# Key/value weight sums kept in HBM, and context sums of the first layer on VectorE

**Trace summary.** One profiled execution on the slowest core, in us unless ns is written; L12 is line 12 of the kernel. 1 busy time (PEld: TensorE's weight loads), 2 busy tenths in 40 slices (PEclk: granted clock), 3 DMA queues, 4 the chain that ended last, 5 costly groups with the idle time before them and its releaser, 6 DMA issues.

```text
span 1475.4 us, 23905 instructions
## 1 busy us (share of the span) xinstructions
PE 1422.9 (96%) x7942; PEld 1197.8 (81%) x7942; DVE 1014.3 (69%) x1834; ACT 844.1 (57%) x1476; POOL 408.9 (28%) x569
## 2 busy tenths in 40 slices
PE   9898999988999999999999999999899999999998
PEld 6776888876888888789777788888688888877887
DVE  7977777877666667668668665566655655677766
ACT  5655666655555556646447455556555555673443
POOL 3636544532322223005135222223222222101000
PEclk9999999998999999999999999999999999999999
DMA  7454544562434344346244433345333434442242
GB/s 272 143 209 170 192 146 164 193 217 95 129 122 130 121 141 143 114 179 214 82 173 165 146 126 124 125 134 173 100 125 126 128 121 149 138 151 94 97 162 99
DMA packets 65518, 215.14 MB, mean 146 GB/s; under 512 B 16976, under 2 KB 21840, under 8 KB 58160
## 3 DMA queue, kind: packets, MB, share of 16 engines
q1 hardware_dynamic: 65424, 213.95, 42.4%
HBM read 180.76 MB, written 33.16 MB: 145 GB/s over the span
## 4 chain that ended last, share of the span: by engine, by line
PE 80%; DVE 9%; issue 4%; ACT 4%; DMA 2%; POOL 2%; SPq 0%; DVEq 0%; POOLq 0%; ACTq 0%
PE g_kbanks L54 12%; PE g_kbanks L56 11%; PE g_kbanks L55 11%; PE g_pobanks L1755 7%; PE g_vbank L54 5%; PE g_vbank L55 5%; PE g_vbank L56 5%; PE g_ktbank L1767 4%; PE g_pobanks L1741 3%; PE g_sbank L1723 3%; PE g_sbank L54 2%; PE g_sbank L55 2%; PE g_sbank L56 2%; PE g_pobanks L54 1%; DVE c_wkv_r L215 1%
## 5 line engine op out<-in xcount | busy, mean ns | idle before, releaser
L54 PE MATMUL g_kbanks<-c_wkv_r,c_cT_r 128*128 128x512 f32 x768 | 313.5, 408 | 13.5 <-ACT c0a_keep L1947 5.9
L56 PE MATMUL g_kbanks<-c_wkv_r,c_cT_r 128*128 128x512 f32 x768 | 303.9, 396 | 0.0
L55 PE MATMUL g_kbanks<-c_wkv_r,c_cT_r 128*128 128x512 f32 x768 | 303.3, 395 | 0.0
L54 PEld LDWEIGHTS g_kbanks<-c_wkv_r,c_cT_r 128*128 128x128 f32 x768 | 145.6, 190 | 45.9 <-DVE c_wkv_r L215 5.7
L56 PEld LDWEIGHTS g_kbanks<-c_wkv_r,c_cT_r 128*128 128x128 f32 x768 | 145.2, 189 | 33.3
L55 PEld LDWEIGHTS g_kbanks<-c_wkv_r,c_cT_r 128*128 128x128 f32 x768 | 145.7, 190 | 27.2
L1635 POOL TENSOR_TENSOR c1a_ms<-c1a_ss,c_const 128x4 f32<-128x4 f32 x64 | 12.9, 201 | 349.5 <-DVE c1a_ss L2062 349.5
L54 PE MATMUL g_vbank<-c_wkv_r,c_cT_r 128*128 128x512 f32 x256 | 101.4, 396 | 0.9 <-DVE c1a_v L2114 0.9
L55 PE MATMUL g_vbank<-c_wkv_r,c_cT_r 128*128 128x512 f32 x256 | 100.9, 394 | 0.0
L56 PE MATMUL g_vbank<-c_wkv_r,c_cT_r 128*128 128x512 f32 x256 | 100.6, 393 | 0.0
L1635 POOL TENSOR_TENSOR c0a_ms<-c0a_ss,c_const 128x4 f32<-128x4 f32 x64 | 12.8, 201 | 305.9 <-DVE c0a_ss L2062 305.7
(11 more groups left out here) (541 smaller groups left out, 3830.7 us busy)
## 6 DMA issues: line engine op xcount, KB each, us to landing
c_cT_r<-ctx_split_dram SPq DMA_DIRECT2D x48, 1024.0 KB, 5.5
c_cT_r<-ctx_split_dram SPq DMA_DIRECT2D x48, 768.0 KB, 4.7
ctx_split_dram<-c_cT_r SPq DMA_DIRECT2D x16, 1792.0 KB, 7.0
c_wkv<-in_l_wo SPq DMA_DIRECT2D x16, 1024.0 KB, 4.9
g_stage<-in_l_wq SPq DMA_DIRECT2D x15, 1024.0 KB, 5.0
e_stage<-in_e_w SPq DMA_DIRECT2D x20, 768.0 KB, 4.2
c_wkv<-in_l_wkv SPq DMA_DIRECT2D x16, 512.0 KB, 6.4
c_cT<-in_ctx SPq DMA_DIRECT2D x32, 256.0 KB, 3.1
```

The source lines that it names most:

```text
L54: nc.tensor.matmul(out, a[0], b[1], start=start, stop=False, skip_group_check=reopen)
L55: nc.tensor.matmul(out, a[0], b[0], start=False, stop=False, skip_group_check=reopen)
L56: return nc.tensor.matmul(out, a[1], b[0], start=False, stop=stop, skip_group_check=reopen)
```

**Starting point.**

| | us |
|---|---|
| time, median of 3 runs | 1478.94 (1477.39 to 1480.23) |
| the profiled execution's own time | 1477.17 |
| its span, first to last instruction | 1475.4 |
| TensorE matmuls busy | 1422.9 (96%) |
| VectorE busy | 1014.3 (69%) |
| ScalarE busy | 844.1 (57%) |
| GpSimd busy | 408.9 (28%) |
| TensorE share of the chain that ended last | 80% |

**Reference program.**

```python
def _L0_xattn_ref(latents, context, Wq, Wk, Wv, Wo, q_norm_w, k_norm_w):
    kv = jnp.concatenate([context, latents], axis=1)   # context: (8, 512, 512), latents: (8, 32, 512)
    q = (latents @ Wq)...                              # 32 heads of 128
    k = (kv @ Wk)...                                   # 8 key/value heads of 128
    v = (kv @ Wv)...
    q = rms_norm(q, q_norm_w)
    k = rms_norm(k, k_norm_w)
    scores = jnp.einsum('bhgqd,bhkd->bhgqk', qg, k) * scale
    probs = jax.nn.softmax(scores, axis=-1)
    ...
```

**Patch.**

- Weight sums. A new class, `WeightSums`, runs during the 32 steps of the first layer's attention. In parts of 256 columns it loads the four raw blocks, forms T1, T4, T3, T2 on GpSimd and stores them in HBM: in the first 16 steps for half 1 of the first layer, in the last 16 for both halves of the second layer.
- The turn. All seven blocks are loaded ready made (the four sums from HBM), each into the place that the block before it leaves free: B11 into the spare place during step 14, the others during step 15, each once the product that read its place is done. Their splits are spread over steps 15 and 16. No difference is formed at a turn.
- Start of the second layer. All seven blocks of half 0 are loaded during the query projection; five low parts are formed in it and two in the first step of the attention, where before it was three and four.
- Start of the first layer. The four differences of the weights move from GpSimd to VectorE.
- Context sums. In the first 16 steps of the first layer the four 128x256 operations a step move from GpSimd to VectorE, ahead of the normalisation of the keys (`normalise(2 * m, 0)`). In the steps of the first unit (m = 0 and 1) the high parts of the contexts are formed later in the step.
- Some semaphores are merged (`copied` in place of four), and a few splits of the output projection's weights change their order.

```diff
@@ class KeyValueWeights @@
+    def chunk_of(self, hf, block):
+        return (block + (self.COUNT if hf else 0)) % 8
+    def load(self, sp, hf, block):
+        place = self.low(hf, block)
+        if block in self.INPUT:
+            src = self.input(hf, self.INPUT[block])
+        else:
+            src = self.kept[hf][:, :, self.KEPT[block], :].rearrange("j p n -> p j n")
+            place = place.rearrange("p (j n) -> p j n", n=src.shape[2])
+        sp.dma_start(place, src).then_inc(self.loaded[block], 16)
...
-            self.difference(self.low(self.T1), self.low(self.T3), self.low(self.B11))
...
+        self.nc.vector.tensor_tensor(low[self.SUMS[i]], low[left], low[right], ALU.subtract).then_inc(self.summed, 1)
...
+    def make_lo(self, dve, hf, block):
+        if self.adds and hf == 0:
+            dve.wait_ge(self.summed, self.READ_BY[block])
+        dve.wait_ge(self.hi_ready, self.COUNT * hf + block + 1)
+        hi, lo = self.block(hf, block)
+        self.nc.vector.tensor_tensor(lo, self.low(hf, block), as_f32(hi), ALU.subtract).then_inc(self.lo_ready, 1)
...
+class WeightSums:
+    PARTS = B // 2
+    COLS = KeyValueWeights.WIDTH // PARTS
...
+    def load(self, sp, hf, j, i):
+        src, half, _ = self.jobs[hf + i]
+        if i == 0:
+            need(sp, self.stored, self.upto(hf, j - 1, hf, 16))
+        for k in range(2):
+            sp.dma_start(self.place[hf][:, i, 2 * k:2 * k + 2, :],
+                         src[2 * k + half].rearrange("p (a n) -> p a n", a=2)[:, :, bass.ds(j * self.COLS, self.COLS)]
+                         ).then_inc(self.loaded, 16)
+    def add(self, pool, hf, j, i):
+        b11, b21, b12, b22 = (self.place[hf][:, i, r, :] for r in range(4))
+        if i == 0:
+            pool.wait_ge(self.loaded, self.upto(hf, j, hf, 32))
+        for k, (out, x, y) in enumerate(((b11, b12, b11), (b12, b22, b12), (b22, b22, b11), (b21, b21, b22))):
+            if k:
+                pool.wait_ge(self.made, self.upto(hf, j, i, 4) + (k - 4))
+            self.nc.gpsimd.tensor_tensor(out, x, y, ALU.subtract).then_inc(self.made, 1)
+    def store(self, sp, hf, j, i):
+        sp.wait_ge(self.made, self.upto(hf, j, i, 4))
+        sp.dma_start(self.jobs[hf + i][2][bass.ds(j, 1), :, :, :].rearrange("j p r n -> p (j r) n"),
+                     self.place[hf][:, i, :, :]).then_inc(self.stored, 16)
@@ Context.sums @@
-            self.nc.gpsimd.tensor_tensor(low[:, out, :], low[:, x, :], low[:, y, :], op).then_inc(self.summed, 1)
+            self.nc.vector.tensor_tensor(low[:, out, :], low[:, x, :], low[:, y, :], op).then_inc(self.summed, 1)
@@ queries @@
-    SUM_AT = (5, 7, 9, 11) if first else (8, 9, 11)
-    T3_AT = None if first else 13
-    HI_AT = (4, 6, 8, 10, 12, 14, 14) if first else (9, 11, 13, 13, 14, 15)
-    LO_AT = (6, 10, 12, 14, 16, 21, 22) if first else (13, 14, 15)
+    SUM_AT = (4, 6, 10, 12) if first else ()
+    HI_AT = (6, 8, 10, 12, 14, 16, 18) if first else (6, 8, 10, 12, 13, 14, 15)
+    LO_AT = (8, 14, 16, 18, 20, 22) if first else (8, 10, 12, 14, 15)
@@ attend, sync @@
+            if par == 0 and side == 0:
...
+                for i in range(1 + hf):
+                    wsums.load(sp, hf, j, i)
+            elif par == 1 and side == 0:
+                for i in range(1 + hf):
+                    wsums.store(sp, hf, j, i)
...
-            if is_at(m, PAIRS // 2 - 3):
-                kvw.load(sp, 1, 2, kvw.raw[:, kvw.SPARE, 0, :])
-                kvw.load(sp, 1, 3, kvw.raw[:, kvw.SPARE, 1, :])
+            if is_at(m, PAIRS // 2 - 2):
+                kvw.load(sp, 1, kvw.B11)
             if is_at(m, PAIRS // 2 - 1):
-                sp.wait_ge(products, made(m, "p1"))
-                kvw.load(sp, 1, 0, kvw.low(kvw.B11))
-                sp.wait_ge(products, made(m, "p2"))
-                kvw.load(sp, 1, 1, kvw.low(kvw.B21))
+                if tail:
+                    wsums.all_stored(sp, 0)
+                turn = zip(ORDER, range(kvw.B21, kvw.COUNT))
+            for name, block in turn:
+                sp.wait_ge(products, made(m, name))
+                kvw.load(sp, 1, block)
@@ attend, gpsimd @@
-            if is_at(m, PAIRS // 2):
-                kvw.turned_t3(pool)
...
-                context.sums(pool, *following(hf, b, side))
...
-                kvw.turned_t2(pool)
+            if tail and par == 0 and side == 1:
+                for i in range(1 + hf):
+                    wsums.add(pool, hf, j, i)
@@ attend, scalar @@
+                if turning:
...
+                    kvw.make_hi(act, 1, kvw.B11)
+                if turned:
+                    kvw.make_hi(act, 1, kvw.T4)
...
-            if prepared(hf, m + 1):
-                for i in range(2):
-                    context.make_hi(act, *following(hf, b, side), i)
+            if not is_at(u, 0):
+                contexts_hi(hf, b, side, m)
...
             nc.scalar.activation(keep[:, 1, :], x_bank, ACT.Copy).then_inc(copied, 1)
+            if is_at(u, 0):
+                contexts_hi(hf, b, side, m)
...
             if turning:
-                for n in range(2, 5):
-                    kvw.turned_hi(act, n)
+                kvw.make_hi(act, 1, kvw.T1)
+                kvw.make_hi(act, 1, kvw.T3)
@@ attend, vector @@
             ot_place(*summed_up(u, par, side, False))
+            if turning:
+                kvw.make_lo(dve, 1, kvw.B11)
+            if turned:
+                kvw.make_lo(dve, 1, kvw.T3)
+            if prepared(hf, m + 1):
+                if not is_at(m, 0):
+                    dve.wait_ge(products, made(m - 1, "p3"))
+                context.sums(dve, *following(hf, b, side))
             normalise(2 * m, 0)
...
             if turning:
-                dve.wait_ge(products, made(m, "p5"))
-                kvw.turned_t1(dve)
-                kvw.turned_lo(dve, 0)
+                kvw.make_lo(dve, 1, kvw.B21)
             if turned:
-                kvw.turned_lo(dve, 5)
-                kvw.turned_lo(dve, 6)
+                kvw.make_lo(dve, 1, kvw.T4)
+                kvw.make_lo(dve, 1, kvw.B22)
...
-            if turning:
-                for n in range(2, 5):
-                    kvw.turned_lo(dve, n)
```

More of the change, by code:

```diff
@@ L177, with __init__ @@
     WIDTH = DC * UW // 2
[L178 to L180 removed]
+    INPUT = {B11: 0, B21: 1, B22: 3}
+    KEPT = {T1: 0, T4: 1, T3: 2, T2: 3}
+    SUMS = (T1, T2, T4, T3)
     READ_BY = {B11: 1, T1: 2, B21: 3, T2: 3, T4: 3, T3: 4, B22: 4}
[L183 to L185 removed]
+    def __init__(self, nc, s, src, kept, adds):
+        self.nc, self.src, self.kept, self.adds = nc, src, kept, adds
         self.start = s.here()
@@ L188, in __init__, with input @@
         self.end = s.here()
-        self.loaded = [s.sem(f"wkv_loaded{i}") for i in range(4)]
-        self.summed = s.sem("wkv_summed")
+        self.loaded = [s.sem(f"wkv_loaded{i}") for i in range(self.COUNT)]
+        self.summed = s.sem("wkv_summed") if adds else None
         self.hi_ready = s.sem("wkv_hi_ready")
         self.lo_ready = s.sem("wkv_lo_ready")
-    def half(self, hf, i):
+    def input(self, hf, i):
         col, at = (hf, i) if i < 2 else (2 + hf, i - 2)
         return self.src[col][:, at * self.WIDTH:(at + 1) * self.WIDTH]
-    def low(self, block):
-        return self.raw[:, block, 1, :]
@@ L220, in first_sum, with load_b12, arrived @@
+    def load_b12(self, sp):
+        sp.dma_start(self.low(0, self.T3), self.input(0, 2)).then_inc(self.loaded[self.T3], 16)
+    def arrived(self, hf, block):
+        return 16 * (hf + (0 if self.adds and block in (self.T1, self.T2, self.T4) else 1))
+    def first_sum(self, dve, i):
+        low = [self.low(0, block) for block in range(self.COUNT)]
         if i == 0:
-            pool.wait_ge(self.loaded[0], 16)
-            pool.wait_ge(self.loaded[2], 16)
-            self.difference(self.low(self.T1), self.low(self.T3), self.low(self.B11))
+            dve.wait_ge(self.loaded[self.B11], 16)
+            dve.wait_ge(self.loaded[self.T3], 16)
+            left, right = self.T3, self.B11
@@ L266, in turned_t4 @@
[L266 to L298, removed]
+            dve.wait_ge(self.loaded[self.B21], 16)
@@ new lines, in first_sum, with make_hi @@
+            left, right = self.B21, self.T2
+        else:
+            left, right = self.B22, self.T3
+        if i:
+            dve.wait_ge(self.summed, i)
+        self.nc.vector.tensor_tensor(low[self.SUMS[i]], low[left], low[right], ALU.subtract).then_inc(self.summed, 1)
+    def make_hi(self, act, hf, block):
+        if self.adds and hf == 0 and block in self.SUMS:
+            act.wait_ge(self.summed, self.SUMS.index(block) + 1)
+        else:
+            act.wait_ge(self.loaded[block], self.arrived(hf, block))
+        self.nc.scalar.activation(self.split[:, self.chunk_of(hf, block), 0, :], self.low(hf, block),
+                                  ACT.Copy).then_inc(self.hi_ready, 1)
@@ new lines, in make_lo, with wait_block, block @@
+    def make_lo(self, dve, hf, block):
```

(97 more changed lines are left out.)

151 lines of the change are left out of this document (56 added, 95 removed).

**After the run.** New time over old: 0.9768, so faster.

| | before | after |
|---|---|---|
| time, median of 4 runs, us | 1479.59 (1477.39 to 1480.64) | 1445.06 (1443.81 to 1446.06) |
| ratio | | 0.9768, 95% interval 0.9751 to 0.9785 |
| span of the profiled execution, us | 1475.4 | 1442.0 |

A forecast was written before the change was run, and what follows sets the result against it. TensorE was taken to bound the steady steps, so savings come only where it waits. Terms 12 + 9 + 5.5 + 3 - 3 - 4 gave 22.5 us saved, so 1456.5 us, range 1446 to 1468.

The forecast's parts named there:

- Where time can come from: Steady steps of both attentions: TensorE bounds the kernel, so time can only come from stretches where it waits, largest the turns.
- The turns: Weight exchanges in both layers: B11's load and the serial differences leave the path; 12 us back from the first, 9 the second.
- The first projection: First layer's projection: VectorE, already 29.39 of 30 us busy, gains the weight and context sums; costs about 3 us.
- Start of the first attention and its first steps: 5.5 us back where TensorE waits while GpSimd sums contexts; VectorE's added sums cost 0.25 us a step, 4 us over sixteen.
- The second layer's projection and start: Around the second attention's start: 3.7 us idle with VectorE 29.46 of 32 us busy; earlier splits give about 3 us.
- Storing and reloading the sums hides: Storing the weight sums and loading them again should hide; no cost in the sum.
- The strongest way to end slower: Sums ahead of key normalisation stretch sixteen steps by 1.7 us each, projection costs 6, turns return 10: about 1494 us.

**Why the prediction was wrong, with the right direction.**

The time fell from 1479.59 to 1445.06 us; the forecast was 1456.5, range 1446 to 1468, from savings and costs that summed to 22.5 us, where the span fell by 33.4. The main cause of the measured outcome is the two exchanges of the weights in SBUF (the turns), 8.7 and 9.05 us, 17.8 of 33.4 us. The rest: the ends of the two attentions 7.2, the first layer's projection 5.2, the second layer's projection and start 3.1, and next to nothing (0.15) for the first attention's start and its first 16 steps together. Against the terms of the forecast, the first projection was off by +8.2 us, the two ends by +7.2, the first turn by -3.3, and the first attention's start and first steps by -1.35; these make up the 10.9 us between 22.5 and 33.4.

- **Where time can come from.** The prediction looked for it only where TensorE waits, since steady steps have none to give. Right: steps 16 to 31 of the first layer and the steady steps of the second moved by at most 0.02 us.
- **The turns, forecast 12 and 9 us back.** The second was right in size (9.05). The first gave 8.7: a mis-sized term. The forecast held that moving B11's load away frees the path. But with B11 loaded early, ScalarE met B21's load at the same place in its queue and stood there for 5.70 us, as it had stood 5.65 us at B11's, and TensorE waited the same 4.0 us behind it. With B21's split moved a few instructions later the first turn gave 12.45 us and the kernel took 1440.6 us. The forecast also named the serial differences as what the path loses; with four operations of their size put back at each turn, which don't wait for one another, the turns lost only 1.9 and 1.6 us and the kernel took 1447.1. The rest, 6.8 and 7.4 us, comes with blocks loaded ready made one by one and with splits spread over two steps that wait for no other block; which of these gives how much stays open. The traces show what went away with them: before, TensorE waited 4.3 us at the first turn and 4.6 at the second for a key normalisation, which on VectorE stood behind three splits in a row. These took 5.66 us, where three alone take 3 x 1.22, because one of GpSimd's differences ran beside them. After, TensorE waits for no key normalisation at either turn (rows below).
- **The first projection, forecast to cost 3 us.** This is the step that failed most: it gained 5.2. The forecast read VectorE's 29.39 busy us of 30 as work and added the new sums to it. A part of that busy time was waiting: a split of 128x1024 took 1.22 us alone and 3.4 us when it began just behind the start of a GpSimd difference of the same size, and the mean of 17 splits was 1765 ns against 1219 afterwards, 9.3 us more. In the kernel before, with only the four weight sums moved to VectorE, the first key product came 4.4 us earlier and the time fell to 1475.1 us, though VectorE had more to do. The engine is not the only way to that gain: with the weight sums alone back on GpSimd in the changed kernel, sums and splits at their new places, the first product also came 4.4 us earlier than before. Both together give 5.2.
- **The ends of the two attentions, not in the sum.** The diff's reordered output splits were described and given no price; they gave 3.57 and 3.61 us. With that order alone undone the kernel took 1452.3 us. Before, the last rounds took 6.3 us each, since the output tile's high part came behind the exponential and VectorE's queue stood for it; with it ahead, a round takes 5.06 us. In the trace of the kernel before TensorE is idle for 2.7 us of the first end and 2.6 of the second, mostly waiting for ScalarE's divided probabilities; the sum had no price for it.
- **Start of the first attention and its first steps, forecast +5.5 and -4 us.** Step 1 gave 4.76 us, steps 2 and 3 took 2.15 back, steps 4 to 15 took 2.46: 0.15 in all against a forecast of 1.5. The gain of step 1 was put down to GpSimd's slow sums. ScalarE did wait 4.3 us for them, ahead of a copy that TensorE needed; but with the context sums back on GpSimd step 1 gained even more (5.66 us). So it isn't the engine of the sums that gives it, and by the rows of ScalarE it is the place of the contexts' high parts, now behind that copy; no run moved these alone. With the sums on GpSimd steps 2 and 3 then lose 5.85 us at a key normalisation. The cost of the sums on VectorE in steps 4 to 15 was real: with them back on GpSimd these steps lost nothing. Its cause was half seen. It is not 0.25 us in every step: five of the twelve, two steps apart, lose 0.6 and 0.3 us in turn. GpSimd's query splits, beside which the context sums are held up (rows below), come in every second step, its weight sums in every fourth.
- **The second layer's projection and start, forecast 3 us back.** Right in size: 3.1, and 1.9 to 3.4 in the traces of runs that changed nothing there. The reason, earlier splits, wasn't tested. The hold-up of the first projection is there too: the splits of the query weights took 1485 ns in the mean before and 1220 after, when GpSimd forms no sums beside them any more.
- **Storing and reloading the sums hides.** Right but for the small losses above: 17.3 MB more moved, and where VectorE had room nothing was lost.
- **The strongest way to end slower**, VectorE's queue stretched by the full 1.7 us in each of sixteen steps, did not come about; the twelve steady ones lost 0.2 us each in the mean.

The rows behind the point on the turns. The kernel before, the first turn, VectorE and then GpSimd; TensorE's waits at the second turn, before and after:

```profile
340.94 5.66 DVE L215 TENSOR_TENSOR c_wkv_r<-c_wkv,c_wkv_r 128x1024 fp32r<-128x1024 f32 x3
```
```profile
341.68 2.71 POOL L206 TENSOR_TENSOR c_wkv<-c_wkv 128x1024 f32<-128x1024 f32 x1
```
```profile
PE g_ktbank L1767 <- DVE c1a_kn L2068: 4.6, 1, 4.6
PE g_kbanks L54 <- DVE c_wkv_r L215: 2.1, 1, 2.1
```
```profile
PE g_kbanks L54 <- DVE c_wkv_r L257: 0.2, 1, 0.2
```

TensorE's wait for the divided probabilities at the first attention's end, before (after, there is none):

```profile
PE g_vbank L1738 <- ACT c0a_p L1885: 2.1, 2, 1.0
```

The rows behind the point on VectorE's busy time. The kernel before, GpSimd and then VectorE: the difference ends at 35.11 us. The split that was under way when it began keeps its time; the one that began at 32.76 ends 1.08 us after the difference:

```profile
32.17 2.94 POOL L206 TENSOR_TENSOR c_wkv<-c_wkv 128x1024 f32<-128x1024 f32 x1
```
```profile
31.62 1.23 DVE L161 TENSOR_TENSOR c0q_w_lo<-g_stage,c0q_w_hi 128x1024 fp32r<-128x1024 f32 x1 [0.24 <-ACT c0q_w_hi L156]
```
```profile
32.76 3.43 DVE L161 TENSOR_TENSOR c0q_w_lo<-g_stage,c0q_w_hi 128x1024 fp32r<-128x1024 f32 x1
```

The kernel after, the four context sums on VectorE in a step in which GpSimd is all but idle and in one in which it splits queries:

```profile
209.67 1.81 DVE L420 TENSOR_TENSOR c_cT<-c_cT 128x256 f32<-128x256 f32 x4
...
224.85 2.76 DVE L420 TENSOR_TENSOR c_cT<-c_cT 128x256 f32<-128x256 f32 x4
```
```profile
225.36 1.51 POOL L1692 TENSOR_TENSOR c0a_q_lo<-c_qT,c0a_q_hi 128x512 fp32r<-128x512 f32 x1
```

**What to carry to other kernels.**

An engine at 98% busy isn't always full: compare the mean of a group with its shortest instances, and ask what the engines beside it were doing, before adding or taking work by the busy share. Where in-order queues feed one bottleneck engine, an operation that waits for a load should stand behind those that the bottleneck waits for; taking one load off the path doesn't shorten the wait if the next one stands in its place. And every reordering in a diff needs its own line in the sum, even one that seems to be a by-product: here it was worth 7 of 33 us.

**What the runs showed of the hardware.**

A VectorE operation with two float32 inputs in SBUF hardly advances if it begins while a large GpSimd operation works on SBUF. It ended 1.1 us behind the GpSimd operation, nearly its whole time alone (1.22 us), after 3.43 us; all four such splits of the first projection took 3.4 us. The one that begins first isn't held up: the split at 31.62 us in the rows above kept 1.23 us, and the GpSimd difference that began beside it took 2.94 us, where one that began beside no split took 2.41. A split beside a GpSimd operation of 128x4 (1.01 us) kept 1.21 us. With the weight sums on GpSimd at the changed places, what VectorE did beside such an operation that began at 30.16 us shows which kinds are held up:

```profile
30.02 0.69 DVE L848 TENSOR_REDUCE c0q_ss<-c0q_sq 128x4 f32<-128x512 f32 x1 [0.66 <-ACT c0q_sq L778]
30.62 0.68 DVE L857 TENSOR_TENSOR c0q_xn<-g_vbank,c0q_rstd 128x512 f32<-128x512 f32 x1
31.55 3.24 DVE L161 TENSOR_TENSOR c0q_w_lo<-g_stage,c0q_w_hi 128x1024 fp32r<-128x1024 f32 x2 [0.24 <-ACT c0q_w_hi L156]
```
```profile
30.16 2.41 POOL L240 TENSOR_TENSOR c_wkv<-c_wkv 128x1024 f32<-128x1024 f32 x1
```

The reduction and the normalisation, whose data come from one SBUF tile and from PSUM, keep their usual 0.69 and 0.68 us; the pair of splits takes 3.24 us instead of 2.36. The Trainium skill, page "GPSIMD Engine Reference", section "Specifications", says that GpSimd's SBUF interfaces are shared with VectorE and that VectorE instructions with two SBUF inputs contend for them. The rows agree: it is those that are stretched.

A load of 512 KB issued in step 15 of the first layer took 10.9 us to land both before (B11) and after (B21), where the DMA engines were busy for 1.00 of the stretch. The loads of the same size at the second layer's turn took 5.6 and 5.7 us before and 4.1 to 6.8 us after, at shares of 0.90 and 0.86.

In the first turn TensorE's mean clock in the records was 0.89 before and 0.95 after, and 1.00 with B21's split later. It fell behind the 4.0 us wait: the eight short products behind that wait took 1.99 us in all, where they take 1.06 without it.
